# Mixture results scattered without addition into four planes by rank of the expert

### What does this kernel compute?

```python
vals, idx = jax.lax.top_k(logits, TOP_K)          # TOP_K = 4
gates_k = jax.nn.softmax(vals, axis=-1)
G = jnp.zeros((M, E), x.dtype).at[jnp.arange(M)[:, None], idx].set(gates_k)
h = jnp.einsum('mh,eoh->emo', t, w1) + b1[:, None, :]
...
y = jnp.einsum('emi,edi->emd', act, w2) + b2[:, None, :]
delta = jnp.einsum('me,emd->md', G, y)
return x + delta.reshape(B, S, H)
...
x = _layernorm(x + _L1_ffn_ref(x, ...), axis=-1)
```

### Which lines change?

Each row has exactly four experts. The scatter of a tile writes each result row, without addition, to one of four planes of 2 MB in HBM: the plane is the rank of the expert among the four of that row, so no row is written twice. The rows X stay in SBUF; nothing is zeroed or stored beforehand. The list of row numbers is built in four parts, by rank, and reduced to the gather's index; a second index, with the plane's offset, is computed for the scatter. At the end the four planes are loaded in the same six groups of columns; GpSimd sums planes 2 and 3, VectorE adds planes 0 and 1 and that sum to X.

```diff
-    acc = [nc.dram_tensor(f"acc{n}", [S + 2 * P, D], F32, kind="Internal").ap() for n in range(2)]
+    planes = nc.dram_tensor("planes", [TOP * S + 4 * P, D], F32, kind="Internal").ap()
...
-            for n in range(2):
-                pad = acc[n][S:S + 2 * P].rearrange("(p n) d -> p (n d)", n=2)
-                sp.dma_start(pad, zero[:, 0:2 * D]).then_inc(acc_stored, 16)
-            sp.dma_start(acc[1][0:S].rearrange("(b p) d -> p b d", b=B),
-                         zero[:, None, 0:D].to_broadcast([P, B, D])).then_inc(acc_stored, 16)
...
-                if i == RW:
-                    sp.wait_ge(b2_added, PAIRS)
-                    sp.dma_start(acc[0][0:S].rearrange("(b p) d -> p b d", b=B),
-                                 X[:].rearrange("p (b d) -> p b d", b=B)).then_inc(acc_stored, 16)
...
-            for n in range(2):
-                sp.wait_ge(y_added[n], 16 * ((TILES + 1 - n) // 2))
+            for j in range(RY):
+                sp.wait_ge(y_sent[j], 16 * ((TILES + RY - 1 - j) // RY))
             for n, (lo, hi) in enumerate(ENDS):
-                for k, to in enumerate((X[:], second)):
-                    sp.dma_start(to[:, columns(n)].rearrange("p (b d) -> p b d", b=hi - lo),
-                                 acc[k][lo * P:hi * P].rearrange("(b p) d -> p b d", b=hi - lo)).then_inc(x_back[n], 16)
+                for k in range(TOP - 1, -1, -1):
+                    sp.dma_start(back[k][:, columns(n)].rearrange("p (b d) -> p b d", b=hi - lo),
+                                 planes[k * S + lo * P:k * S + hi * P].rearrange("(b p) d -> p b d", b=hi - lo)).then_inc(x_back[n], 16)
...
             def scatter(i):
                 pool.wait_ge(y_ready, i + 1)
-                reached(pool, y_added[i % 2], 16 * (i // 2))
                 nc.gpsimd.indirect_dma_start(
-                    acc[i % 2], bass.IndirectOffsetOnAxis(index[:, i:i + 1], 0),
-                    y[i % RY][:, 0], None, compute_op=ALU.add).then_inc(y_added[i % 2], 16)
+                    planes, bass.IndirectOffsetOnAxis(target[:, i:i + 1], 0),
+                    y[i % RY][:, 0], None).then_inc(y_sent[i % RY], 16)
...
                 if i == 1:
-                    pool.wait_ge(acc_stored, 64)
+                    pool.wait_ge(target_ready, 1)
...
-            for n in BY_POOL:
-                pool.wait_ge(x_back[n], 32)
-                nc.gpsimd.tensor_tensor(X[:, columns(n)], X[:, columns(n)], second[:, columns(n)],
+            for n in range(len(ENDS)):
+                pool.wait_ge(x_back[n], 16 * TOP)
+                nc.gpsimd.tensor_tensor(back[2][:, columns(n)], back[2][:, columns(n)], back[3][:, columns(n)],
                                         ALU.add).then_inc(pool_summed, 1)
...
-                            act.wait_ge(y_added[(i - 1 - RY) % 2], 16 * ((i - 1 - RY) // 2 + 1))
+                            act.wait_ge(y_sent[(i - 1) % RY], 16 * ((i - 1) // RY))
...
-                        m = nc.tensor.matmul(list_ps, lines[k // 2][:, at - k // 2 * 2 * B], col[:, at], start=(at == 0), stop=(at == TOP * B - 1))
+                        m = nc.tensor.matmul(list_ps[:, k], lines[k // 2][:, at - k // 2 * 2 * B], col[:, at], start=(at == 0), stop=(at == TOP * B - 1))
...
-            pe.wait_ge(index_ready, 1)
+            pe.wait_ge(shifts_ready, 1)
...
-                nc.vector.scalar_tensor_tensor(spare[:], list_ps, 0.0, padrow, ALU.is_equal, ALU.mult).then_inc(spare_ready, 1)
+                nc.vector.tensor_reduce(listed, list_ps.rearrange("p k c -> p c k"), AX.X, ALU.add).then_inc(listed_ready, 1)
+                dve.wait_ge(listed_ready, 1)
+                nc.vector.scalar_tensor_tensor(spare[:], listed, 0.0, padrow, ALU.is_equal, ALU.mult).then_inc(spare_ready, 1)
                 dve.wait_ge(spare_ready, 1)
-                nc.vector.scalar_tensor_tensor(index[:], spare[:], -1.0, list_ps, ALU.add, ALU.add).then_inc(index_ready, 1)
+                nc.vector.scalar_tensor_tensor(index[:], spare[:], -1.0, listed, ALU.add, ALU.add).then_inc(index_ready, 1)
+                nc.vector.scalar_tensor_tensor(shifts, list_ps, 0.0, plane_at[:, :, None].to_broadcast([P, TOP, COLS]),
+                                               ALU.is_gt, ALU.mult).then_inc(shifts_ready, 1)
...
+                nc.vector.tensor_tensor(target[:], moved, beyond, ALU.add).then_inc(target_ready, 1)
...
-                    if n in BY_POOL:
-                        dve.wait_ge(pool_summed, BY_POOL.index(n) + 1)
-                    else:
-                        dve.wait_ge(x_back[n], 32)
-                        nc.vector.tensor_tensor(X[:, columns(n)], X[:, columns(n)], second[:, columns(n)],
+                    dve.wait_ge(x_back[n], 16 * TOP)
+                    for k in range(2):
+                        nc.vector.tensor_tensor(X[:, columns(n)], X[:, columns(n)], back[k][:, columns(n)],
                                                 ALU.add).then_inc(x_summed, 1)
-                        dve.wait_ge(x_summed, n + 1 - sum(k < n for k in BY_POOL))
+                        dve.wait_ge(x_summed, 3 * n + k + 1)
+                    dve.wait_ge(pool_summed, n + 1)
+                    nc.vector.tensor_tensor(X[:, columns(n)], X[:, columns(n)], back[2][:, columns(n)],
+                                            ALU.add).then_inc(x_summed, 1)
```

More of the change, by code:

```diff
@@ L47 @@
     "m_norm": [P, KC], "m_gate": [P, KC, 16], "m_bgate": [P, 16], "m_b2": [16, D],
-    "m_tri": [P, P], "m_tab": [P, P + 3 * B + 80],
+    "m_tri": [P, P], "m_tab": [P, P + 3 * B + 2 * 80 + 4],
 }
@@ L2011, in mixture @@
     padrow = tab[:, P + 2 * B + PERE:P + 2 * B + PERE + COLS]
+    far_row = tab[:, P + 2 * B + PERE + COLS:P + 2 * B + PERE + 2 * COLS]
+    plane_at = tab[:, P + 2 * B + PERE + 2 * COLS:P + 2 * B + PERE + 2 * COLS + TOP]
     ones = room.sb("ones", [P, P])
@@ L2053, in mixture @@
     index = room.sb("index", [P, COLS], mybir.dt.uint32)
+    after = passed[:].rearrange("p t e -> p (t e)")
+    shifts = after[:, 0:TOP * COLS].rearrange("p (k c) -> p k c", k=TOP)
+    listed, moved, beyond = (after[:, (TOP + n) * COLS:(TOP + n + 1) * COLS] for n in range(3))
+    target = room.sb("target", [P, COLS], mybir.dt.uint32)
     gT = room.early["ctx"][0:E, B * D // 2:B * D].rearrange("p (n t) -> p n t", n=4)
-    second = tT[:].rearrange("p n c q t -> p (n c q t)")
+    w2_room = w2[:].rearrange("p e c d -> p (e c d)")
+    back = [w2_room[:, 0:B * D], w2_room[:, B * D:2 * B * D], tT[:].rearrange("p n c q t -> p (n c q t)"),
+            lines[0][:].rearrange("p q t -> p (q t)").bitcast(F32)]
     spare_room = room.early["ctx"]
@@ L2072, in mixture @@
     b_ps = up_ps + y_ps + x_ps[::-1]
-    pos_ps, list_ps, g_ps = y_ps[1], x_ps[0][:, 0:COLS], (x_ps[1], y_ps[0])
+    pos_ps, list_ps, g_ps = y_ps[1], x_ps[0][:, 0:TOP * COLS].rearrange("p (k c) -> p k c", k=TOP), (x_ps[1], y_ps[0])
     cleared, ones_ready, first_ready, w2_loaded = room.sems(
@@ L2093, in mixture @@
     g_turned, g_copied, b2_made, b2_added = room.sems("g_turned g_copied b2_made b2_added")
-    rows_stored, acc_stored = room.sems("rows_stored acc_stored")
+    rows_stored = room.sem("rows_stored")
+    listed_ready, shifts_ready, moved_ready, beyond_ready, target_ready = room.sems(
+        "listed_ready shifts_ready moved_ready beyond_ready target_ready")
     w_loaded = [room.sem(f"w_loaded{j}") for j in range(RW)]
     x_loaded = [room.sem(f"x_loaded{j}") for j in range(RX)]
-    y_added = [room.sem(f"y_added{n}") for n in range(2)]
+    y_sent = [room.sem(f"y_sent{j}") for j in range(RY)]
     ready = room.sem("ready")
@@ L2104, in mixture @@
     ENDS = [(0, 2), (2, 4), (4, 8), (8, 12), (12, 14), (14, 16)]
-    BY_POOL = (2, 3)
     x_back = [room.sem(f"x_back{n}") for n in range(len(ENDS))]
@@ L2145, in _ @@
                     w_loaded[i % RW], 16)
-            for n in range(2):
-                sp.wait_ge(y_added[n], 16 * ((TILES + 1 - n) // 2))
+            for j in range(RY):
+                sp.wait_ge(y_sent[j], 16 * ((TILES + RY - 1 - j) // RY))
             for n, (lo, hi) in enumerate(ENDS):
-                for k, to in enumerate((X[:], second)):
-                    sp.dma_start(to[:, columns(n)].rearrange("p (b d) -> p b d", b=hi - lo),
-                                 acc[k][lo * P:hi * P].rearrange("(b p) d -> p b d", b=hi - lo)).then_inc(x_back[n], 16)
+                for k in range(TOP - 1, -1, -1):
+                    sp.dma_start(back[k][:, columns(n)].rearrange("p (b d) -> p b d", b=hi - lo),
+                                 planes[k * S + lo * P:k * S + hi * P].rearrange("(b p) d -> p b d", b=hi - lo)).then_inc(x_back[n], 16)
             for n, (lo, hi) in enumerate(ENDS):
-                sp.wait_ge(x_back[n], 32)
                 sp.wait_ge(dve_normed, n + 1)
@@ L2445, in route @@
                 dve.wait_ge(list_made, 1)
-                nc.vector.scalar_tensor_tensor(spare[:], list_ps, 0.0, padrow, ALU.is_equal, ALU.mult).then_inc(spare_ready, 1)
```

(35 more changed lines are left out.)

### What does the profiler show before the change?

How to read it: one execution, slowest core, us unless ns; L and a number is a source line. 1 busy time by engine, 2 the same in 40 slices (tenths; PEclk the granted TensorE clock), 3 DMA queues, 4 the chain that set the end, 5 groups by cost and what they waited for, 6 DMA issues and landing times. The chain is left out here.

```text
span 1767.3 us, 29911 instructions
## 1 busy us (share of the span) xinstructions
PE 1440.9 (82%) x9238; PEld 1130.4 (64%) x9238; DVE 1106.0 (63%) x2779; ACT 990.0 (56%) x2393; POOL 778.3 (44%) x640
## 2 busy tenths in 40 slices
PE   6889999999999369999968999987822468999882
PEld 5778888888887235555546766665622457788771
DVE  4555666666655667777636343445679776777774
ACT  4766666666666247777663343423467484555442
POOL 3545656665665121111000166641255305777773
PEclk9999999999999679999977899997955558999996
DMA  4111000000000253223123288841000077999996
GB/s 131 49 60 37 1 1 1 1 1 1 1 1 1 71 131 84 69 69 84 30 85 105 80 217 232 219 111 48 1 0 1 0 259 220 240 240 239 231 242 164
DMA packets 91039, 166.06 MB, mean 94 GB/s; under 512 B 11840, under 2 KB 64720, under 8 KB 88592
## 3 DMA queue, kind: packets, MB, share of 16 engines
q1 hardware_dynamic: 67808, 132.35, 24.3%
q0 software_dynamic: 22656, 31.76, 9.6%
q10 hardware_dynamic: 432, 0.20, 0.0%
HBM read 125.51 MB, written 38.23 MB: 93 GB/s over the span
## 5 line engine op out<-in xcount | busy, mean ns | idle before, releaser
L302 POOL TENSOR_TENSOR all_ctx<-all_ctx,A_sin 128x512 f32<-128x512 f32 x128 | 165.5, 1293 | 233.4 <-ACT all_ctx L332 233.4
L841 DVE TENSOR_REDUCE B_negmax<-bank 128x2 f32<-128x512 f32 x256 | 164.6, 688 | 51.2 <-PE bank L763 49.0
L690 ACT ACTIVATE B_pr<-bank 128x512 f32<-128x512 f32 x256 | 147.9, 602 | 72.0 <-PE bank L754 69.9
L331 ACT COPY all_ctx<-bank 64x512 f32<-64x512 f32 x128 | 74.8, 585 | 180.2 <-DVE A_qT L495 177.2
L2336 PE MATMUL bank<-F_t,F_w 128*128 128x128 f32 x1264 | 155.8, 277 | 0.4 <-ACT F_t L2231 0.4
L2336 PEld LDWEIGHTS bank<-F_t,F_w 128*128 128x128 f32 x1264 | 149.2, 194 | 0.8 <-issue 0.8
L2174 POOL DMA_INDIRECT acc<-all_ctx,F_index x79 | 126.5, 1602 | 46.5 <-ACT all_ctx L2250 14.3
L763 PE MATMUL bank<-B_KS,B_QS 128*128 128x256 bf16 x512 | 102.2, 284 | 18.9 <-DMA B_QS<-spread 14.3
L185 PE MATMUL bank<-A_xT_hi,A_wqk_hi 128*128 128x512 f32 x256 | 108.4, 423 | 11.2 <-DVE A_wqk_lo L464 11.2
L754 PE MATMUL bank<-B_QS,B_KS 128*128 128x256 bf16 x512 | 99.6, 278 | 14.7 <-DMA B_QS<-B_shift 10.1
L2167 POOL DMA_INDIRECT all_ctx<-rows,F_index x79 | 78.0, 987 | 71.5 <-DVE F_index L2448 47.8
(11 more groups left out here) (416 smaller groups left out, 4219.0 us busy)
## 6 DMA issues: line engine op xcount, KB each, us to landing
F_w<-in_m_wb SPq DMA_DIRECT2D x79, 514.0 KB, 4.7
C_lines<-in_f_wb SPq DMA_DIRECT2D x18, 608.0 KB, 5.4
BC_up<-in_f_wb SPq DMA_DIRECT2D x14, 608.0 KB, 4.5
spread<-B_part SPq DMA_DIRECT2D x16, 384.0 KB, 2.8
c_acc<-C_zero SPq DMA_DIRECT2D x2, 2304.0 KB
BC_down<-in_f_wb SPq DMA_DIRECT2D x7, 608.0 KB, 5.4
all_ctx<-in_wqk SPq DMA_DIRECT2D x16, 256.0 KB, 3.2
F_w_all<-in_m_w SPq DMA_DIRECT2D x1, 4096.0 KB, 13.5
```

What stands on the lines that cost most here:

```text
L302: nc.gpsimd.tensor_tensor(to, to, sin[:, None, :].to_broadcast([P, BG, P]), ALU.mult).then_inc(turned[i], 1)
L690: nc.scalar.activation(pr[h % (2 * HB)][:], s_ps[h % 2][:], ACT.Exp).then_inc(p_ready, 1)
L841: nc.vector.tensor_reduce(negmax[:, :, g], m_ps[g % 2][:], AX.X, ALU.max, negate=True).then_inc(max_ready, 1)
```

### How long did it take before?

| what | value |
|---|---|
| time, median of 3 runs | 1764.78 us (1764.14 to 1769.53) |
| the profiled execution's own time | 1769.08 us |
| its span in the trace | 1767.3 us |
| PE (TensorE) busy | 1440.9 us, 82% of the span |
| DVE (VectorE) busy | 1106.0 us, 63% |
| ACT (ScalarE) busy | 990.0 us, 56% |
| POOL (GpSimd) busy | 778.3 us, 44% |
| first to last scatter of this stage | 1479.0 to 1736.4 us |

### What was expected?

GpSimd was taken to bound the loop over 79 tiles, its late gathers delaying TensorE; -28 us for the loop, +10 for the end and +0.6 for the index computation gave -17 us, hence 1747 us, range 1736 to 1767.

### Did it help?

The kernel now needs 1.1% less time.

The changed kernel took 1748.67 us (median of 4 runs, 1746.56 to 1753.97), the kernel before, run beside it, 1767.15 us (4 runs, 1764.14 to 1775.39). The ratio is 0.9885, 95% interval 0.9864 to 0.9906: faster by 1.15%. The prediction was 1747 us.

A forecast was written before the change was run, and what follows sets the result against it.

The forecast's parts named there:

- GpSimd bounds the loop, TensorE could step in 2.87 us: Loop over 79 tiles: GpSimd needs 3.2 us per tile, while TensorE's transposes for tiles 7 and 8 start 2.87 us apart.
- A plain scatter costs about as much as a gather: Loop: a scatter without addition taken to be near the gather's 987 ns, so GpSimd needs 2.6 us per tile.
- 28 us off the loop, of 34 at most: Loop, 70 tiles: 34 us saved at most, 28 counted, since some gathers and weights will still be late.
- The waits between scatters and the late first scatter: Loop: the chain between scatters and the store of X holding the first scatter back are dropped; no separate size given.
- 10 us more at the end, from 4 MB more to load: End: 4 MB more to load are 12 us; 10 us charged, some old tail being VectorE trailing the loads.
- 0.6 us for the longer index computation ahead of the loop: Ahead of the loop: the longer index computation adds 0.6 us.

### Why was the prediction right?

The kernel became faster by 1.15% (ratio 0.9885, 0.9864 to 0.9906), 1748.67 us where 1747 us was forecast. The main cause: a scatter without addition takes GpSimd 1018 ns instead of 1602 ns, so that GpSimd no longer sets the pace of the loop over the tiles. With the addition put back alone (onto planes zeroed ahead of the loop), everything else as changed, a scatter took 1595 ns, the kernel took 1770.83 us (ratio 1.0008 to the kernel before) and the 70 tiles from the 8th to the 78th took 222.5 us instead of 201.0. GpSimd was back to back there, 3.18 us per tile, and 70 x 3.18 is 222.6. That GpSimd's time sets the pace, and not the work of the DMA engines, was shown apart: with plain scatters and one more small gather of 4 bytes per row, GpSimd needed 3.84 us per tile, the tiles took 264.5 us and the kernel 1815.62 us, while the DMA engines were busy for 0.67 of the stretch, against 0.92 in the changed kernel and 0.99 with the addition. Nor do crowded DMA engines make the adding scatter long: in an earlier stage it took 1.55 us of GpSimd while they were busy for 0.48 of the time.

- **GpSimd bounds the loop, TensorE could step in 2.87 us: right.** Before, TensorE waited 24.0 us for gathers in the 70 tiles; after the change they took 200.96 us, 2.871 us each, and TensorE was busy throughout.
- **A plain scatter costs about as much as a gather: right.** It was a guess without a row of that operation: 1018 ns against 975 ns. The Trainium skill, page "DMA: Bandwidth & Descriptors", section "SWDGE vs HWDGE vs iDMA", says that the descriptors of DMAs issued from GpSimd are computed by code on its cores. No run here shows descriptors. The traces show packets: a scatter with addition made 96 packets more and took 0.58 us more of GpSimd. That the one comes from the other was not tested.
- **28 us off the loop, of 34 at most: too careful.** The prediction took 6 us off because some gathers and weights would still be late; that step failed. None was: TensorE did not wait once for a gather or for weights in the 70 tiles after the change, and the loop gave back 34.1 us.
- **The waits between scatters and the late first scatter were counted among what is dropped; they are the small part.** With all those waits and stores put back, but not the addition, the 70 tiles took 205.1 us, 4.1 us more than with the change, and the kernel 1755.6 us. The addition alone makes 21.6 of the loop's 34.1 us, and 8.4 us come only where both meet (by one trace each). The first scatter starts no earlier than before (1479.46 and 1479.0 us), since the longer start makes its tile ready at 1478.7 us instead of 1476.6.
- **10 us more at the end, from 4 MB more to load: about the size, but for the wrong reason.** From tile 78 to the end it was 13.1 us more: 3.6 us less up to the first load, and then 43.86 instead of 27.17 us. The failed step is that the loads set this stretch, with the three additions per column group on VectorE priced at next to nothing beside them. With half of the loads left out it was only 2.0 us shorter. With two of VectorE's three additions per column group left out, and all loads made, it was 6.9 us shorter: 9.8 us more than before, about what the prediction had charged for the loads. Without GpSimd's sums it was 4.2 us shorter, because VectorE's additions of 1024 columns then took 1.22 us and not up to 3.2. So the end is set by VectorE's additions, slowed beside GpSimd's sums, with the loads and the sums that wait for them some 7 us behind as the next limit. The kernel's time alone does not tell these three runs from the changed kernel; the stretch does, since it was 43.4 to 43.9 us in all six traces that left it as changed. The Trainium skill, page "SBUF — State Buffer", section "Who interferes with whom", says that a VectorE instruction with two inputs in SBUF contends with a GpSimd instruction that reads SBUF; the trace agrees (1.22 us alone, 1.96 us in the mean beside the sums).
- **0.6 us for the longer index computation ahead of the loop: it was about 2.2.** The step counted only the longer way to the gather's index. It left out that VectorE computes the scatter's index at once, ahead of the additions for which TensorE's first transposes wait: from the first instruction after the list product to those transposes it is 7.58 us instead of 5.35. Up to tile 8 the traces differ by 2.1 us.

The sum was -28 for the loop, +10 for the end and +0.6 for the start, -17 us; the traces have -34.1 + 13.1 + 2.1 = -18.9. The mechanism of the gain was right. That the total came out closer than its terms was luck: the loop gave 6 us more than counted, the end and the start took 4.6 us more, and the two errors largely cancelled.

### What carries over to other kernels?

Where an engine that is only 44% busy over the whole program issues two indirect DMAs per tile, add up its instructions and the gaps between them for one tile of that loop, and compare the sum with the fastest step that the other engines show while work lies ready: that found the bound and the gain here. The addition in a scattering DMA took time of the engine that issues it (0.58 us of GpSimd for 128 rows here), and it is worth dropping where that engine sets the pace and the sum can be made once at the end. What is moved to the end has to be priced by the engine that does it, beside what runs at the same time, and not only by the bytes that are loaded.

### What did the runs show of the hardware?

- On GpSimd an indirect scatter of 128 rows of 1 KB took 1.60 us with addition and 1.02 us without; a gather took 0.98 us. The adding scatter was as long (1.55 us) where the DMA engines were busy for only 0.48 of the time.
- Between two indirect DMAs GpSimd stood idle for 0.30 us even when it had nothing to wait for; a memset after a gather began at once, and 0.17 us passed between its end and the next scatter.
- The length of a gather on GpSimd hardly depended on its bytes: 4 bytes per row took 0.95 us, about 1 KB per row 0.98 us.
- A memset of 744 columns on GpSimd (0.74 us) held up VectorE: two small instructions beside it took 0.81 and 0.69 us instead of 0.18 and 0.17.
- The share of time in which the DMA engines are busy did not tell what sets the pace: 0.99 with the addition put back and 0.67 in the slowest loop of all.
- Beside GpSimd's sums, VectorE's additions of 1024 columns took up to 3.2 us instead of 1.22 us, and GpSimd's sum of that size took up to 3.38 us where it took 2.33 us before.
